# One matmul for a strip's four heads, and the shared feed-forward between the two phases of a two-layer decoder

### What does this kernel compute?

```python
def _L0_xattn_ref(queries, values, mask, ...):            # one of three softmax attentions
    logits = einsum('bhqd,bhkd->bhqk', q, k) / np.sqrt(D_HEAD)   # 16 heads of 8
    probs = softmax(where(mask == 0, -1e9, logits))
    ctx = einsum('bhqk,bhkd->bhqd', probs, v)
    return ctx @ Wo.T + bo

def _L1_ffn_ref(x, gate_w, gate_bias, Wg, Wu, Wd, Sg, Su, Sd):   # H=128, I=88, E=64
    rw = _route(x, gate_w, gate_bias)                     # 8 of 64 experts a token, weighted
    expert_out = vmap(_mlp)(Wg, Wu, Wd)                   # _mlp = silu(x @ g.T) * (x @ u.T) @ d.T
    routed = einsum('eth,te->th', expert_out, rw)
    shared = _mlp(x, Sg, Su, Sd)                          # 2 x 88 hidden features
    return routed + shared

x = x + _L0_attn_ref(_layernorm(x), ...)
x = x + _L0_xattn_ref(_layernorm(x), ctx, mask, ...)
x = x + _L0_ffn_ref(_layernorm(x), ...)
x = x + _L1_attn_ref(_layernorm(x), ...)
x = x + _L1_xattn_ref(_layernorm(x), ctx, ...)
x = x + _L1_ffn_ref(_layernorm(x), ...)
```

### Which lines change?

It does two things. In `scores`, the by-query matmuls of a strip, one for each of its four heads (128 or 120 columns), become one matmul with 512 or 480 columns, and they stand ahead of the selector's and the keys' matmuls. The shared feed-forward leaves the steps of the second phase: its 32 groups run between the phases, each in whole (both halves in one pass, with two buffers in PSUM), on four rings of loads, beside the last batch's routing on VectorE. The first six steps stand in TensorE's order at tick 75, the rest behind the last tick. The experts' weights load in four parts, behind the loads of shared groups 4 to 7, and TensorE and VectorE start the second phase when all 32 groups are summed. Some small constants move in memory, and `s_act`, `s_hid` and the rings lie over memory that the first phase no longer uses then.

```diff
@@ scores @@
+                for c in strips:
+                    if by_query:
+                        rows_c = slice(M * c, M * c + M)
+                        mm = pe.matmul(wide[:, c, :].rearrange("p (i n) -> p i n", i=4)[:, :, 0:sk], q[rows_c, :],
+                                       keys[rows_c, :, 0:sk], start=mask is None, stop=True, skip_group_check=True)
+                        if c == strips[-1]:
+                            mm.then_inc(D[f"{k}_p{half}"], 1)
                 for i in range(4):
                     for c in strips_t:
...
                 for i in range(4):
-                    for c in strips:
-                        if by_query:
-                            rows_c = slice(M * c, M * c + M)
-                            mm = pe.matmul(wide[:, c, i * P:i * P + sk], q[rows_c, :], keys[rows_c, i, 0:sk],
-                                           start=mask is None, stop=True, skip_group_check=True)
-                            if i == 3 and c == strips[-1]:
-                                mm.then_inc(D[f"{k}_p{half}"], 1)
                     for c in strips_t:
@@ block.sync, behind the first phase @@
+            done(sp, "r_e", NSEQ - 1)
+            done(sp, "r_g", NSEQ - 1)
+            done(sp, "r_no", NSEQ - 1)
+            done(sp, "h_rs", NSEQ - 1)
...
+            def load_shared(g):
+                if g >= R_S:
+                    sp.wait_ge(s_summed, g - R_S + 1)
+                sp.dma_start(own_t[:, g % R_S, :, :], lnt_d[g * SH:(g + 1) * SH].rearrange("s f n -> f s n")).then_inc(own_in[g % R_S], 16)
+                sp.dma_start(res[:, g % R_S, :, :], res_d[g * SH:(g + 1) * SH].rearrange("s n f -> n s f")).then_inc(own_in[g % R_S], 16)
+
+            for g in range(NSH):
+                load_shared(g)
+                part = g - R_S
+                if 0 <= part < W_PARTS:
+                    a, b = part * (E // W_PARTS), (part + 1) * (E // W_PARTS)
+                    sp.dma_start(w_gu[:, a * 2 * I:b * 2 * I], wgu_d[:, a * 2 * I:b * 2 * I]).then_inc(w_in, 16)
+                    sp.dma_start(w_down[:, a * P:b * P], wdown_d[:, a * P:b * P]).then_inc(w_in, 16)
             sp.wait_ge(tables, 1)
...
-            sp.dma_start(w_gu[:, :], wgu_d).then_inc(w_in, 16)
-            sp.dma_start(w_down[:, :], wdown_d).then_inc(w_in, 16)
@@ block.tensor @@
+            def shared(k):
+                if k < NSH:
+                    pe.wait_ge(own_in[k % R_S], 32 * (k // R_S + 1))
+                    if k >= 2:
+                        pe.wait_ge(s_made, k - 1)
+                    for c in range(2):
+                        for j in range(2):
+                            a = w_at["shared_gu"][0] + (2 * j + c) * I
+                            mm = pe.matmul(SGU[k % 2][0:I, c, j * SH * P:(j + 1) * SH * P], w[:, a:a + I],
+                                           own_t[:, k % R_S, :, :].rearrange("p q n -> p (q n)"), start=True, stop=True)
+                    mm.then_inc(sgu_mm, 1)
+                g = k - 2
+                if 0 <= g < NSH:
+                    pe.wait_ge(s_made, g + 1)
+                    if g >= 2:
+                        pe.wait_ge(s_summed, g - 1)
+                    for q in range(SH):
+                        for c in range(2):
+                            mm = pe.matmul(SY[g % 2][:, q * P:(q + 1) * P], s_hid[:, g % 2, c, q * P:(q + 1) * P],
+                                           s_down[:, c * P:(c + 1) * P], start=c == 0, stop=c == 1)
+                    mm.then_inc(sy_mm, 1)
...
             for n in range(TICKS):
                 ctx_keys_values("d", 2, n - 6, 3, ("h_rs", n - 9))
+                if n == NSEQ + 11:
+                    for k in range(SH_BEFORE + 2):
+                        shared(k)
                 if (n - 15) % GR == 0:
                     ranks((n - 15) // GR, 1, ("r_e", n - 10))
...
+            for k in range(SH_BEFORE + 2, NSH + 2):
+                shared(k)
+            pe.wait_ge(s_summed, NSH)
             pe.wait_ge(table_in, 32)
-            pe.wait_ge(w_in, 32)
...
+            pe.wait_ge(w_in, 32 * W_PARTS)
@@ block.tensor, steps of the second phase @@
-                if t < NP:
-                    g, r = t // SH_EVERY, t % SH_EVERY
-                    if r in SH_GU:
-                        shared_gu(g, SH_GU.index(r))
-                    if r == SH_DOWN:
-                        shared_down(g)
@@ block.scalar @@
+            for g in range(NSH):
+                act.wait_ge(sgu_mm, g + 1)
+                if g >= 2:
+                    act.wait_ge(s_made, g - 1)
+                nc.scalar.activation(s_act[:, g % 2, :, :], SGU[g % 2][0:I, :, 0:SH * P], ACT.Silu).then_inc(s_acted, 1)
@@ block.vector @@
+            def shared(k):
+                if k < NSH:
+                    dve.wait_ge(s_acted, k + 1)
...
+                    nc.vector.tensor_tensor(s_hid[:, k % 2, :, :], s_act[:, k % 2, :, :], SGU[k % 2][0:I, :, SH * P:2 * SH * P],
+                                            ALU.mult).then_inc(s_made, 1)
+                g = k - 2
+                if 0 <= g < NSH:
+                    dve.wait_ge(sy_mm, g + 1)
...
+                    nc.vector.tensor_tensor(acc[...], res[...], SY[g % 2][:, 0:SH * P], ALU.add).then_inc(s_summed, 1)
...
-            for n in range(TICKS):
+            for n in range(NSEQ + 11):
...
+            def along(steps):
+                nonlocal at
+                for _ in range(steps):
+                    route(NSEQ - 1)
+                shared(at)
+                at += 1
+
+            while at < SH_BEFORE:
+                along(4)
+            choose(NB - 1)
+            ranks_out(NB - 1, 1)
+            while state[NB - 1] != "end":
+                along(4)
...
+            while at < NSH + 2:
+                along(0)
+            dve.wait_ge(s_summed, NSH)
             dve.wait_ge(table_in, 32)
```

More of the change, by code:

```diff
@@ L110, in build @@
         identb = sa("identb", [P, P], BF16)
-        upperb = sa("upperb", [P, P], BF16)
         causal4 = sa("causal4", [P, 4, P], BF16)
@@ L121, in build @@
         sign_w = sa("sign_w", [P, P])
-        gate_b = sa("gate_b", [P, E])
         eps = sa("eps", [P, 1])
@@ L132, in build @@
         own_rows = sa("own_rows", [P, C4])
-        dest0 = sa("dest0", [P, 1])
         def three(name, i=None):
@@ L197, in build @@
         rows = sa("rows", [P, 4, GR, ROW])
+        upperb = sa("upperb", [P, P], BF16)
+        gate_b = sa("gate_b", [P, E])
+        dest0 = sa("dest0", [P, 1])
         sc = sa("sc", [P, 3, GR, E])
@@ L236, in build @@
         table = sb("table", [1, 2 * TCOLS * P], I32)
+        SH, R_S = 2, 4
+        NSH = NSEQ // SH
+        own_t = sb("own_t", [P, R_S, SH, P])
+        res = sb("res", [P, R_S, SH, P])
+        s_act = sb("s_act", [I, 2, 2, SH * P])
+        s_hid = sb("s_hid", [I, 2, 2, SH * P])
+        acc = sb("acc", [P, NSEQ, P])
         NP, R_T, R_Y, R_D, R_H = NT // 2, 8, 4, 8, 3
@@ L245, in build @@
         y = sb("y", [P, R_Y, 2, P])
[L246 to L250, removed]
         R_G = 4
@@ L298, in build @@
         y_sent = [sem(f"y_sent{u}") for u in range(R_Y)]
-        own_in = [sem(f"own_in{u}") for u in range(2)]
+        own_in = [sem(f"own_in{u}") for u in range(R_S)]
         sgu_mm, s_acted, s_made, sy_mm, s_summed = (sem(n) for n in ("sgu_mm", "s_acted", "s_made", "sy_mm", "s_summed"))
@@ L324, in entries @@
             return e
-        SH, SH_EVERY = 2, NP // (NSEQ // 2)
-        SH_GU, SH_ACT, SH_MUL, SH_DOWN, SH_SUM = (0, 3), (1, 4), (2, 5), 6, 8
+        W_PARTS = 4
+        SH_BEFORE = 4
         X = (small[:, 0, :], wide[:, 2, :])
@@ L334, in build @@
         Y = (small[:, 3, :], wide[:, 1, :])
-        SHARED = wide[:, 0, :]
+        SGU = (wide[:, 0:2, :], wide[:, 2:4, :])
+        SY = (small[:, 2, :], small[:, 3, :])
         PER_B = GR * P * TOPK // P
@@ L402, in _ @@
                     clear(3 * PER_B // PER_CLEAR + n * (PER_B // PER_CLEAR // GR) + i)
+            done(sp, "r_e", NSEQ - 1)
+            done(sp, "r_g", NSEQ - 1)
+            done(sp, "r_no", NSEQ - 1)
+            done(sp, "h_rs", NSEQ - 1)
+            for i in range(4):
+                filled(sp, res_out, NSEQ - 4 + i)
+                filled(sp, lnt_out, NSEQ - 4 + i)
+            def load_shared(g):
[10 more added lines that the diff above has]
+                    sp.dma_start(w_down[:, a * P:b * P], wdown_d[:, a * P:b * P]).then_inc(w_in, 16)
             sp.wait_ge(tables, 1)
@@ L413, in _ @@
                 sp.wait_ge(sent[i], 16 * TOPK * GR * (NB // 4))
[L414 to L423, removed]
             def load_got(s):
@@ L433, in store_sum @@
                 sp.dma_start(out_d[s], acc[:, s, :]).then_inc(stored, 16)
-            load_shared(0)
             for t in range(NP):
@@ L440, in _ @@
                              ).then_inc(tok_in[t % R_T], 16)
-                if t % SH_EVERY == SH_EVERY - 1:
-                    load_shared(t // SH_EVERY + 1)
                 for s in range(EARLY):
@@ L757, in _ @@
```

(18 more changed lines are left out.)

### Where does the old version spend its time?

The page is one execution under the profiler, slowest core; times in us unless marked ns, Lnnn a source line. Parts: engine busy times, 40 slices in busy tenths (PEclk is TensorE's granted clock), DMA queues, the critical chain, the costliest instruction groups (busy, mean ns, idle before and its releaser), DMA issues.

```text
span 2895.0 us, 105239 instructions
## 1 busy us (share of the span) xinstructions
PE 2465.7 (85%) x39366; PEld 2044.3 (71%) x39618; DVE 1654.3 (57%) x4865; ACT 1415.7 (49%) x4418; POOL 1828.2 (63%) x2203
## 2 busy tenths in 40 slices
PE   3789999999999999999999999976058888888883
PEld 2567777777777777777787777765046777677773
DVE  2345566666766667666666676654323455555555
ACT  0345555555555555555555555542034444445452
POOL 2233333666667666667676666665757777777775
PEclk9899999999999999999999999985579998989987
DMA  8211111222232323232323221112655677777774
GB/s 245 62 51 40 53 53 43 79 83 86 83 91 78 92 77 91 78 93 75 95 74 95 73 81 46 49 52 72 192 193 172 195 230 223 223 222 226 227 231 138
DMA packets 345940, 337.40 MB, mean 117 GB/s; under 512 B 106679, under 2 KB 311055, under 8 KB 345104
## 3 DMA queue, kind: packets, MB, share of 16 engines
q1 hardware_dynamic: 302440, 225.72, 26.9%
q0 software_dynamic: 43008, 104.93, 10.5%
HBM read 137.58 MB, written 192.94 MB: 114 GB/s over the span
## 4 chain that ended last, share of the span: by engine, by line
PE 63%; issue 10%; POOL 10%; DMA 7%; ACT 6%; DVE 3%; DVEq 1%; SPq 0%; ACTq 0%; POOLq 0%
PE wide L588 8%; DMA ys_d<-y,dest 7%; PE small L636 7%; PE wide L581 6%; PE small L641 6%; POOL ys_d L1231 6%; PE wide L575 4%; PE wide L569 4%; PE wide L565 4%; POOL xs_d L1196 3%; PE small L505 3%; PE small L651 2%; ACT pt_h L944 2%; PE small L495 2%; ACT pt_a L944 2%
## 5 line engine op out<-in xcount | busy, mean ns | idle before, releaser
L1231 POOL DMA_INDIRECT ys_d<-y,dest x576 | 558.4, 969 | 191.4 <-issue 145.2
L1196 POOL DMA_INDIRECT xs_d<-rows,idx x512 | 530.1, 1035 | 115.9 <-issue 115.9
L1349 DVE TENSOR_REDUCE mx_b<-wide 128x8 f32<-128x960 f32 x128 | 148.2, 1158 | 194.7 <-PE wide L581 194.6
L1349 DVE TENSOR_REDUCE mx_h<-wide 128x8 f32<-128x960 f32 x128 | 148.2, 1158 | 156.7 <-PE wide L581 156.7
L1730 DVE CAST dest<-tok 128x1 int32 x576 | 77.1, 152 | 279.7 <-DMA ys_d<-y,dest 183.4
L944 ACT ACTIVATE pt_h<-wide 120x1024 f32<-120x1024 f32 x128 | 132.1, 1032 | 213.9 <-PE wide L588 213.9
L1349 DVE TENSOR_REDUCE mx_a<-wide 128x8 f32<-128x1024 f32 x128 | 156.7, 1224 | 106.2 <-PE wide L581 105.7
L944 ACT ACTIVATE pt_a<-wide 128x1024 f32<-128x1024 f32 x128 | 131.2, 1025 | 132.8 <-PE wide L588 132.7
L944 ACT ACTIVATE pt_b<-wide 120x1024 f32<-120x1024 f32 x128 | 131.4, 1027 | 107.6 <-PE wide L588 91.3
L831 PE MATMUL small<-consts,hid 128*88 128x128 f32 x576 | 119.1, 291 | 56.7 <-ACT hid_t L1084 34.2
L1142 POOL TENSOR_SCALAR ln_b<-x_b,mv,rstd 128x128 f32<-128x128 f32 x64 | 54.6, 852 | 166.8 <-ACT rstd L884 166.8
(11 more groups left out here) (348 smaller groups left out, 7946.3 us busy)
## 6 DMA issues: line engine op xcount, KB each, us to landing
tok<-xs_d SPq DMA_DIRECT2D x288, 256.0 KB
xs_d<-zeros SPq DMA_DIRECT2D x72, 768.0 KB
got<-ys_d SPq DMA_DIRECT2D x64, 512.0 KB, 5.2
xs_d<-nowhere SPq DMA_DIRECT2D x72, 256.0 KB
ys_d<-y,dest POOLq DMA_INDIRECT x576
xs_d<-rows,idx POOLq DMA_INDIRECT x512
w_gu<-wgu_d SPq DMA_DIRECT2D x1, 5632.0 KB
x_in<-x_d SPq DMA_DIRECT2D x64, 64.0 KB, 1.8
```

The lines of the kernel that those rows point to most:

```text
L1196: nc.gpsimd.indirect_dma_start(out=xs_d, out_offset=bass.IndirectOffsetOnAxis(ap=idx[:, b % 2, q, j:j + 1], axis=0), in_=rows[:, b % 4, q, ...
L1231: nc.gpsimd.indirect_dma_start(out=y_rows, out_offset=bass.IndirectOffsetOnAxis(ap=dest[:, t % R_D, i, :], axis=0), in_=y[:, t % R_Y, i, : ...
L1349: nc.vector.tensor_reduce(mx[k][:, s % 2, 2 * half:2 * half + 2, :], wide[:, 2 * half:2 * half + 2, :].rearrange("p c (i n) -> p c i n", i ...
```

### How long did it take before?

| what | value |
|---|---|
| median of 3 runs | 2895.81 us |
| the profiled execution: own time, span | 2896.82 us, 2895.0 us |
| TensorE busy (matmuls), weight loads | 2465.7 us (85%), 2044.3 us |
| VectorE, ScalarE, GpSimd busy | 1654.3, 1415.7, 1828.2 us |
| matmul instructions | 39366 |
| chain that ended last: PE, issue, POOL, DMA | 63%, 10%, 10%, 7% |
| by software-made DMAs / by the others | 104.93 MB / 225.72 MB |
| gate and up weights of the experts | one DMA of 5632.0 KB |

### Did it help?

New time over old: 1.0217, so slower.

The changed kernel takes 2955.69 us (median of 8 runs, 2950.68 to 2961.29), and the kernel before, run beside it, 2893.15 us (8 runs, 2890.58 to 2896.67). The ratio is 1.0217, with a 95% interval of 1.0205 to 1.0228: slower by 62.5 us. The profiled execution took 2962.68 us, 7 us above that median, with a span of 2960.9 us (2895.0 us before), so the two traces differ by 65.9 us where the medians differ by 62.5.

A forecast was written before the change was run, and what follows sets the result against it. The prediction took TensorE to bound the first phase and GpSimd's indirect writes the second. From 2896 us it took 15 for the scores and 8 for the fill, added 45 for the gap: 2918 us, range 2852 to 2965.

The forecast's parts named there:

- The merged scores: First phase, scores: columns set the pace, keys' strips still end last; at most 38 us gained, 15 put in.
- The second phase: Second phase: GpSimd's one indirect write per 1.27 us is the limit; removing the shared feed-forward brings only a quicker fill.
- The fill: Start of the second phase: quicker without the shared feed-forward, about 8 us gained.
- The gap: Between the phases: the second phase waits for the last shared group and starts about 45 us later, between 10 and 60.
- TensorE's pace: Shared groups in the gap: perhaps 2.8 us each at full clock; some 24 after the weights are 67 us more.
- the 98 us that I said were to be had: DMA between the phases: 27 MB of shared loads, weights and sends need about 115 us where some 98 are available.
- the queue's order: Loads in the gap: the weights' four parts stand ahead of later shared groups in one queue, which wait some 60 us.

### Why was the prediction right about the direction and wrong about the size?

**Main cause.** The shared feed-forward cost the second phase next to nothing and is in series in the gap between the phases. Left out of the kernel before, it saves 3 us (2893.17 for 2896.29 us); left out of the changed kernel, it saves 64.5 us (2891.17 for 2955.69 us). The second phase is paced by GpSimd's indirect writes: 236 in 300 us, whether TensorE is busy 248 of them or, with the shared feed-forward left out, 222; and from the first write to the last 733.1 us before, 732.5 us after. So what other engines no longer do there is hardly a gain, and every microsecond by which the phase begins later is a loss: the first write starts at 2202.8 us in place of 2136.1.

**The merged scores.** I forecast 15 us gained, at most 38, since the keys' strips end each block with or without the merge. That mechanism was right, as far as one block shows it: it takes 1.30 us in place of 1.28. By it the gain is nothing, and the 15 us were put in without a row that shows them: with the merge alone the kernel takes 2896.95 us for 2896.29 (ratio 1.0006, 0.9996 to 1.0016).

**The second phase.** I forecast that GpSimd's one write per 1.27 us sets it and that nothing but a quicker fill comes back, 8 us. The first was right. The fill was over-sized: from TensorE's first transpose to the first write it is 7.6 us for 10.2, so 2.6 us.

**The gap.** I forecast a start of the second phase 45 us later, between 10 and 60; its first transpose came 69.3 us later, its first write 66.7. This is the step that failed, in size and partly in its reason. I had the weights stand ahead of later shared loads in one queue for 60 us, and then 24 groups at 2.8 us, TensorE's pace, 67 us. How 45 us come of these was not worked out: 60 and 67 less the 98 us that I said were to be had are 29. The runs show in its place:

- It isn't the queue's order. With the weights on ScalarE's queue the kernel still took 2959.15 us, and a shared load beside them 18.78 us in place of 2.45. In the changed kernel TensorE's two long waits for loads beside the weights are 9.0 and 7.0 us, not 60.
- The groups didn't run at TensorE's pace. With four buffers a load could start only when the group four before it had been summed, and sum, issue, load and matmuls stood in one chain. The last 27 groups took 99.9 us, 3.7 us each, with the wait of 7.0 us beside the weights among them. With a fifth buffer (and the weights on ScalarE's queue) a group took 2.5 us and the kernel 28 us less than with four, 2931.1 us for 2959.15. This is the largest mis-sized term that a run has shown.
- The table of experts stands behind the shared loads in SyncE's order. Its way to DRAM and back (9.8 and 2.4 us), which was over long before the last send in the kernel before, now comes last, though the table was made by 2119.4 us, with the first rows' load behind it: last sum ended at 2187.9 us, first rows' transpose at 2195.2, so 7.3 us.
- TensorE has a wait of 14.4 us at 2067 us that no load or engine ends. It is filled by 131 semaphore waits of the pipeline's last ticks, none held up, one every 0.106 us; they stand ahead of the seventh shared group, whose load had landed 8.6 us before they were through. The same runs of waits took 14.9 and 16.4 us in the kernels with five buffers (136 and 150 waits). In the kernel before TensorE had nothing else to do then; I had put nothing in for them.
- The last batch's ranks, which give its rows their places with the experts, stand behind the first six shared groups in TensorE's order. Held up there, 9.0 us of it by a load beside the weights, their matmuls ran at 2066.7 us in place of 2034.7, GpSimd waited 8.2 us for the places that follow from them, and its last send came 11.8 us later (2131.2 for 2119.4). The prediction has nothing of this either; here the shared groups end later still, so it did not set the time.

Counted from the last send, the gap's term comes apart so: at 2131.2 us 14 of the 32 groups had been summed, the other 18 took 56.7 us more, and the table and the first rows 7.3 us. In the kernel before it was 6.5 us from the last send to the first transpose (2119.4 to 2125.9). How much of the 56.7 us each cause above would give back was tried only for the buffers.

So the sum had the right sign for the right main reason, and 2918 us was too low because the gap's term was 24 us short (69.3 for 45) and 15 + 8 us were put in as gains of which under 3 came.

### What carries over to other kernels?

Before work is taken out of a phase, look for the engine that works back to back in it; if the work isn't on that engine, moving it brings little (here 3 us) and can cost much more. A gap in which the matmul engine idles isn't free when DMA is nearly full in it and the next phase waits for its last item: price the chain of one item (sum, issue, load, compute) against the buffers, not the busy time of the engine. Another queue didn't shield small loads from large ones. Instructions that only wait take time too: look at what stands ahead of the moved work in each engine's order.

### What did the runs show of the hardware that was not expected?

Large transfers held up small ones on either queue: 128 KB shared loads, which by the changed kernel's chain took 2.1 to 3.4 us behind the weights, took 11.75 and 8.08 us while the weights were in flight in the same queue, and 18.78 and 13.85 us with the weights in another; the table's 5 KB took 33.89 us in place of 9.79. The weights' packets are 8.8 KB and the shared loads' 0.5 KB, but no run tells apart whether it is the size of the packets or the number of bytes in flight. GpSimd's sends alone did not do it: beside them, with the weights issued last, a shared load took 2.3 us (median).

A semaphore wait that was already met still took TensorE's sequencer 0.106 us: 131 of them in a row took 14.4 us, 150 took 16.4 us.

TensorE's granted clock fell within these waits. In the changed kernel it was 0.66 from 2050 to 2100 us, a mean between its two levels (0.5 and 1.0 of full, 1.2 and 2.4 GHz), and a group's first eight instructions took 3.7 us behind waits of 9.0 and 14.4 us, for 1.96 us where the groups follow closely (0.96 from 2100 to 2150 us).

Eight 128-column matmul instructions of one strip and two of 512 columns took a block of about the same length (1.28 and 1.30 us), so with strips side by side the count of weight loads and instructions had no price of its own here.
